# A gated cross-attention and ternary feed-forward layer: exponential taken from PSUM, P transposed by the DMA queue, scores in two row tiles

## The diff under test

ScalarE takes the exponential straight from PSUM, one instruction of 77 columns for each head, with minus the scaled maximum as bias; VectorE no longer subtracts. The high and low fp16 halves of P are made in SBUF before the transposition, and two DMA transposes a tile put them into `pt`. Scores of blocks 0 to 2 run as pairs of matmuls on 64 rows each, that write to different banks (block 3 stays whole); heads are reordered in the weights to suit. `expd` and `sc_prod` now count two parts of a tile (12 heads and 4). The loop works three pairs at once: scores of pair i, product with V of pair i-1, output projection of pair i-2. The sums of magnitudes are spread over 8 pairs, not 4, and the ternary chunks are made in pairs 8 to 15, with fp16 intermediates and two vector operands fewer.

```diff
-            def scores(i, s, to):
+            def score_pairs(i, s):
+                for t in range(DB - 1):
+                    for n, (a, b) in enumerate(QKV_ORDER):
+                        for k in range(2):
+                            rows, h0 = slice(2 * HD * k, 2 * HD * (k + 1)), SIDE * k + 2 * t
+                            last = nc.tensor.matmul(sc_ps[:, 512 * k + 2 * t * S:512 * k + 2 * (t + 1) * S],
+                                                    q[rows, a, t, s * P:(s + 1) * P], kd[rows, b, s, h0 * S:(h0 + 2) * S],
+                                                    start=(n == 0), stop=(n == 2))
+                return last
+            def score_fours(i, s):
+                for n, (a, b) in enumerate(QKV_ORDER):
+                    last = nc.tensor.matmul(sc_ps[:, 1024:1024 + HPB * S], q[:, a, DB - 1, s * P:(s + 1) * P],
+                                            kd[:, b, s, LAST * S:HS], start=(n == 0), stop=(n == 2))
+                return last
+            def scores(i, s, first=False):
                 nc.tensor.wait_ge(q_ready, 2 * i + 2)
-                for t in range(DB):
...
-                last.then_inc(sc_prod, 1)
+                if not first:
+                    nc.tensor.wait_ge(expd, 2 * (2 * i + s) - 1)
+                score_pairs(i, s).then_inc(sc_prod, 1)
+                if not first:
+                    nc.tensor.wait_ge(expd, 2 * (2 * i + s))
+                score_fours(i, s).then_inc(sc_prod, 1)
...
+                        def turn_p(i, s):
+                            sp.wait_ge(ph_hi, 2 * i + s + 1)
+                            if i:
+                                sp.wait_ge(pv_prod, 2 * i + s - 1)
+                            sp.dma_start_transpose(pt[:, s, 0].rearrange("p (j n) -> p j n", j=NJ), ph[:, s, 0]).then_inc(p_turned[s], 16)
+                            sp.wait_ge(ph_lo, 2 * i + s + 1)
+                            sp.dma_start_transpose(pt[:, s, 1].rearrange("p (j n) -> p j n", j=NJ), ph[:, s, 1]).then_inc(p_turned[s], 16)
...
+                        def ternarize(c):
+                            w = c // 8
+                            pool.wait_ge(w_in[c % 2], 16 * (c // 2) + 16)
+                            g.tensor_scalar(wt[:, c, :], wc[c % 2][:], thr[:, 0, w:w + 1], None, ALU.is_gt)
+                            if c:
+                                pool.wait_ge(w_done, c)
+                            g.tensor_scalar(wb[:], wc[c % 2][:], thr[:, 1, w:w + 1], None, ALU.is_lt).then_inc(w_cmp, 1)
+                            pool.wait_ge(w_cmp, c + 1)
+                            g.tensor_tensor(wt[:, c, :], wt[:, c, :], wb[:], ALU.subtract).then_inc(w_done, 1)
...
-                        def transpose_p(i, s, banks, final=False):
...
                         def weigh_v(i, s):
+                            pe.wait_ge(p_turned[s], 32 * i + 32)
...
+                        def turn(i, before=2, live=True, q_ahead=True, x_next=True, group=None, group_done=None, gammas=False):
+                            one, two = before >= 1, before >= 2
+                            if live and one:
+                                scores(i, 0)
+                            if two:
+                                transpose_o(i - 2, 1)
+                                project_o(i - 2, 0)
...
+                                weigh_v(i - 1, 0)
...
+                                project_o(i - 2, 1)
+                            if live:
+                                scores(i, 1)
...
+                                project_q(i + 1, 0, Q_BANKS[0])
...
+                                transpose_o(i - 1, 0)
+                                project_q(i + 1, 1, Q_BANKS[1])
+                                transpose_x(i + 2, 0, X_BANKS[0])
...
+                                transpose_x(i + 2, 1, X_BANKS[1])
...
+                                weigh_v(i - 1, 1)
...
-                        def exp(i, s):
-                            act.wait_ge(shifted, 2 * i + s + 1)
-                            a.activation(pr[:, s, 0:HS], pr[:, s, 0:HS], ACT.Exp, scale=esc[:]).then_inc(expd, 1)
+                        def exp(i, s, side):
+                            act.wait_ge(nb_ready, 2 * (2 * i + s) + side + 1)
+                            for h in range(*HEADS[side]):
+                                at = 512 * (h // SIDE) + (h % SIDE) * S
+                                last = a.activation(pr[:, s, h * S:(h + 1) * S], sc_ps[:, at:at + S], ACT.Exp,
+                                                    bias=nb[:, s, h:h + 1], scale=esc[:])
+                            last.then_inc(expd, 1)
-                        def p_high(i, s, banks):
...
+                        def p_high(i, s, first=False):
+                            act.wait_ge(expd, 2 * (2 * i + s) + 2)
+                            if not first:
+                                act.wait_ge(p_turned[s], 32 * i)
+                            a.mul(ph[:, s, 0, 0:HS], pr[:, s, :], P_SCALE).then_inc(ph_hi, 1)
...
-                        def shift_scores(i, s, banks=sc_ps):
...
+                        def maxima(i, s):
+                            for side, (h0, h1) in enumerate(HEADS):
+                                n = 2 * (2 * i + s) + side + 1
+                                to = mxs[:, s, h0:h1]
+                                dve.wait_ge(sc_prod, n)
+                                v.tensor_reduce(to.rearrange("p (k h) -> p k h", k=2) if side == 0 else to,
+                                                SC_GRID[side], AX.X, ALU.max).then_inc(maxd, 1)
+                                dve.wait_ge(maxd, n)
+                                v.tensor_scalar(nb[:, s, h0:h1], to, nesc[:], None, ALU.mult).then_inc(nb_ready, 1)
+                        def p_low(i, s):
+                            dve.wait_ge(ph_hi, 2 * i + s + 1)
+                            v.scalar_tensor_tensor(ph[:, s, 1, 0:HS], pr[:, s, :], P_SCALE, ph[:, s, 0, 0:HS],
+                                                   ALU.mult, ALU.subtract).then_inc(ph_lo, 1)
```

More of the change, by code:

```diff
@@ L52, in rows_of, with head_at @@
     return min(P, HS - P * j)
+SIDE = 6
+LAST = 2 * SIDE
+def head_at(t, r):
+    return SIDE * (r // 2) + 2 * t + r % 2 if t < DB - 1 else LAST + r
 def build(nc, x, ctx_t, wq_t, wk_t, wv_t, wo_t, w_ffn, lnw, lnb, gates, out):
@@ L265, in build, with kd_grid @@
                     "tanh_made", "maxima_in_a_row", "maximum_found", "maximum_spread"))
-                def kd_grid(part, h):
-                    return kd[HD * h:HD * (h + 1), part].rearrange("p b (t q s) -> p b t q s", t=DB, q=HPB)[:, :, :, h, :]
+                def kd_grid(part, r):
+                    rows = kd[HD * r:HD * (r + 1), part]
+                    pairs = rows[:, :, 0:LAST * S].rearrange("p b (k t q s) -> p b k t q s", k=2, t=DB - 1, q=2)
+                    fours = rows[:, :, LAST * S:HS].rearrange("p b (q s) -> p b q s", q=HPB)
+                    return pairs[:, :, r // 2, :, r % 2, :], fours[:, :, r, :]
                 def k_rows(h):
@@ L390, in _ @@
                         pe.wait_ge(xt_ready, 4)
-                        scores(0, 0, sc_ps)
+                        scores(0, 0, first=True)
                     @block.scalar
@@ L523, in build @@
             with run:
-                pr = sb(run, "pr", [P, 2, NJ * P])
+                pr = sb(run, "pr", [P, 2, HS])
+                ph = sb(run, "ph", [P, 2, 2, NJ * P], f16)
                 mxs = sb(run, "mxs", [P, 2, NH])
+                nb = sb(run, "nb", [P, 2, NH])
                 pt = sb(run, "pt", [P, 2, 2, NJ * P], f16)
@@ L534, in build @@
                 asum2 = sb(run, "asum2", [P, 2])
[L535 to L544, removed]
+                PW = 8
+                wb = sb(run, "wb", [P, CW], f16)
                 PV_BANKS = ((V1, T0), (X0, V0))
@@ L547, in build @@
                     "p a (h c) -> p a h c", h=8) for n in (3, 6)]
[L548 to L554, removed]
+                OT_BANKS = (V0, X0)
+                O_BANKS = (V0, T1)
+                Q_BANKS = (X0, V1)
+                X_BANKS = (T0, T1)
+                HEADS = ((0, LAST), (LAST, NH))
+                SC_GRID = (sc_ps[:, 0:1024].rearrange("p (k n) -> p k n", k=2)[:, :, 0:SIDE * S].rearrange("p k (h s) -> p k h s", h=SIDE),
+                           sc_ps[:, 1024:1024 + HPB * S].rearrange("p (h s) -> p h s", h=HPB))
+                (maxd, nb_ready, ph_hi, ph_lo, pad_zero, pv_prod, rcp, normed, ot_prod, ot_hi, ot_ready, o_prod, x_done,
+                 wo_hi, wo_lo, abs_done, asum_done, g_prod, tseq, thr_made, w_cmp, w_done) = (sem("a_" + n) for n in (
+                    "maxima", "exp_bias", "p_hi", "p_lo", "p_pad_zeroed",
                     "pv_product", "rcp_done", "o_normed", "ot_product", "ot_hi", "ot_ready", "o_product", "x_done",
-                    "wo_hi", "wo_lo", "abs_done", "abs_sums_added", "gamma_product", "threshold_seq", "thresholds_made", "w_compared", "w_done", "threshold_set", "pr_zeroed"))
```

(166 more changed lines are left out.)

231 lines of the change are left out of this document (42 added, 189 removed).

## The computation

```python
# x: (2, 2048, 512), context: (2, 77, 512), 16 heads of 32
def xattn(query, kv_source, w_q, w_k, w_v, w_o):
    q = (query @ w_q.T).reshape(B, T_q, 16, 32)
    k = (kv_source @ w_k.T).reshape(B, 77, 16, 32)
    v = (kv_source @ w_v.T).reshape(B, 77, 16, 32)
    attn = softmax(einsum('bqhd,bkhd->bhqk', q, k) * 32 ** -0.5, axis=-1)
    return einsum('bhqk,bkhd->bqhd', attn, v).reshape(B, T_q, 512) @ w_o.T

def ffn(x, W_fc, ln_w, ln_b, W_proj):          # hidden width 2048
    h = gelu(einsum('btd,hd->bth', x, absmean(W_fc)))       # absmean: weights to -1, 0, 1
    return einsum('bth,dh->btd', layernorm(h, ln_w, ln_b), absmean(W_proj))

x = x + tanh(g_xattn[0]) * xattn(layernorm(x), ctx_1024, ...)
x = x + tanh(g_ffn[0]) * ffn(layernorm(x), ...)
```

## Baseline

| | before |
|---|---|
| median of 3 runs | 870.02 us |
| profiled execution, its own time | 869.48 us |
| span in the trace | 867.4 us |
| TensorE busy | 824.8 us (95%) |
| VectorE busy | 735.7 us (85%) |
| ScalarE busy | 413.2 us (48%) |
| GpSimd busy | 405.2 us (47%) |
| mean granted TensorE clock | 0.992 of full speed |

### Profiler output for the unedited kernel

How to read it: one execution, slowest core, us unless ns; L and a number is a source line. 1 busy time by engine, 2 the same in 40 slices (tenths; PEclk the granted TensorE clock), 3 DMA queues, 4 the chain that set the end, 5 groups by cost and what they waited for, 6 DMA issues and landing times.

```text
span 867.4 us, 15796 instructions
## 1 busy us (share of the span) xinstructions
PE 824.8 (95%) x5872; PEld 502.2 (58%) x5872; DVE 735.7 (85%) x1058; ACT 413.2 (48%) x675; POOL 405.2 (47%) x304
## 2 busy tenths in 40 slices
PE   5889999999999999889999999999999999999996
PEld 4577788877777787634444544544544445445443
DVE  7799999999999989977869779699599698796895
ACT  3366564344444444445445365265355454552650
POOL 2320008988888600026536346256265364362471
PEclk9899999999999999999999999999999999999999
DMA  8057430211111000000001001000000010010001
GB/s 282 2 211 251 169 122 27 71 48 48 48 48 48 0 0 2 1 1 1 1 1 48 1 1 50 1 12 36 0 36 12 0 48 0 0 48 0 13 37 49
DMA packets 16546, 38.53 MB, mean 44 GB/s; under 512 B 1665, under 2 KB 2177, under 8 KB 16513
## 3 DMA queue, kind: packets, MB, share of 16 engines
q1 hardware_dynamic: 16512, 38.09, 12.4%
HBM read 29.69 MB, written 8.39 MB: 44 GB/s over the span
## 4 chain that ended last, share of the span: by engine, by line
PE 48%; ACT 3%; DVE 3%; issue 2%; DMA 0%; ACTq 0%; DVEq 0%; SPq 0%
PE R L1095 26%; PE Z L1084 19%; DVE gw L1199 2%; ACT gf L1162 2%; PE SB L1109 2%; ACT sq L1173 1%; PE SB L1076 1%; PE XB L1076 1%; ACT gw L1168 1%; DVE s L1204 1%; PE XB L1117 0%; DMA out<-ob 0%; DVE s L1207 0%; DVE ob L1236 0%; DVE g_st L136 0%
## 5 line engine op out<-in xcount | busy, mean ns | idle before, releaser
L1095 PE MATMUL R<-wt,gw 128*128 128x512 f16 x1024 | 236.6, 379 | 8.5 <-DVE gw L1199 8.5
L1050 POOL TENSOR_TENSOR s<-s,sq 128x512 f32<-128x512 f32 x112 | 159.3, 1422 | 133.4 <-ACT sq L1173 131.3
L1162 ACT ACTIVATE gf<-Z 128x512 f32<-128x512 f32 x128 | 75.7, 591 | 223.3 <-PE Z L1084 223.3
L1199 DVE SCALAR_TENSOR_TENSOR gw<-gf,wsc,gw 128x512 f16<-128x512 f32 x128 | 136.9, 1070 | 44.6 <-ACT gw L1168 44.2
L1095 PEld LDWEIGHTS R<-wt,gw 128*128 128x128 f16 x1024 | 99.6, 98 | 123.4 <-issue 12.5
L1207 DVE TENSOR_TENSOR s<-s,gf 128x512 f32<-128x512 f32 x112 | 150.5, 1344 | 0.0
L1084 PE MATMUL Z<-g_xt,wt 128*128 128x512 f16 x512 | 117.9, 379 | 1.1 <-PEq L562 1.1
L1084 PE MATMUL Z<-g_xt_odd,wt 128*128 128x512 f16 x512 | 117.7, 379 | 0.0
L1168 ACT ACTIVATE gw<-gf,wsc 128x512 f16<-128x512 f32 x128 | 92.5, 722 | 4.4
L681 PE MATMUL psum<-wo,ot 128*128 128x512 f16 x384 | 88.2, 379 | 6.7 <-DVE ot L852 6.7
L196 PE MATMUL psum<-xt,wq 128*128 128x256 f16 x768 | 91.4, 273 | 0.7 <-DVE pr L952 0.7
(11 more groups left out here) (148 smaller groups left out, 1114.1 us busy)
## 6 DMA issues: line engine op xcount, KB each, us to landing
xs<-x SPq DMA_DIRECT2D x16, 512.0 KB, 5.7
wt<-w_ffn SPq DMA_DIRECT2D x8, 1024.0 KB, 5.3
wc<-w_ffn SPq DMA_DIRECT2D x16, 512.0 KB, 3.3
out<-ob SPq DMA_DIRECT2D x32, 256.0 KB, 2.0
wt<-wk_t SPq DMA_DIRECT2D x1, 1024.0 KB, 6.0
wt<-wq_t SPq DMA_DIRECT2D x1, 1024.0 KB, 8.1
wt<-wv_t SPq DMA_DIRECT2D x1, 1024.0 KB, 11.1
wt<-wo_t SPq DMA_DIRECT2D x1, 1024.0 KB, 13.1
```

The costliest lines, as they stand in the source:

```text
L1050: g_.tensor_tensor(s12[:, 1], s12[:, 1], sq[:, h % 4], ALU.add).then_inc(s2_done, 1)
L1095: last = mm(R[tt][:, :], gw[:, a, h, tt * P:(tt + 1) * P], wpr[:, h, :], start=(h == 0 and a == 0), stop=(h == HB - 1 and a == 1))
L1162: a_.activation(gf[:, h % GR], Z[h % NZ][:, :], ACT.Gelu, scale=1.0 / X_SCALE).then_inc(gelu_done, 1)
L1199: v.scalar_tensor_tensor(gw[:, 1, h, :], gf[:, h % GR], wsc[:, h:h + 1], gw[:, 0, h, :], ALU.mult, ALU.subtract).then_inc(gw_ready, 1)
```

## Timing with the edit

New time over old: 1.055, so slower.

The changed kernel takes 917.71 us (median of four runs, 916.87 to 919.96), the kernel before 870.19 beside it; the ratio is 1.055, 95% interval 1.053 to 1.058. The profiled execution spans 916.8 us. These are the first parts of its page: engine totals, then the granted clock and the DMA share in 40 slices of 22.9 us.

The account below looks back on a forecast made before the run. TensorE was taken to bound the attention stage at 20.6 us a pair; a new period of 18 to 19.5 us over some 15 periods saves 16 to 39 us, likeliest 28, giving 842 us, 8 in 10 between 818 and 872.

Parts of the forecast that it names:

- its own work would fall from 20.6 to 17 to 18 us a pair: Attention stage: TensorE sets the pace at 20.6 us a pair and drops to 17 to 18 us.
- what the two were priced at: TensorE, attention stage: losing P's fp32 transposes saves 2.5 us a pair, side-by-side score halves up to 0.6 us a tile.
- VectorE, put at 17.5 us a turn: Attention stage: VectorE loses subtractions of 2 x 1.44 us, pays about 0.8 us for split maxima and biases, landing near 17.5.
- with that loop I put the period at 18 to 19.5 us: Attention stage: a pair takes 18 to 19.5 us, saving 16 to 39 us over some 15 periods.
- The exponentials of 77 columns were put at 0.25 us each: ScalarE: 16 exponentials take 4 us instead of 1.33, so 5.4 us more a pair, staying below 17 us.
- the loop was named: Attention stage: ScalarE sits in the loop scores, maximum, exponential, next scores; period put at 18 to 19.5 us.
- priced only as a neighbour: Attention stage: VectorE exceeds 17.5 us where P's low half, read from SBUF, meets GpSimd, busy 17.70 of 21 us.
- The ends about balance: Start and end of the attention stage: about no net cost, the later start of P's product hidden by the deeper pipeline.
- The slower case that the prediction named: Queue: four transposes a pair at 6 us without overlap make a pair 24 us, kernel near 921; slower overall had 0.16.

## Looking back

### Why the prediction was wrong

The kernel was forecast at 842 us and faster; it came out at 917.71, slower. The loss has three parts, by the traces: 2.7 us from the scores of pair 1 to those of pair 9 (turns 1 to 8; a turn is one pass of the loop, one pair's worth of work), 21.4 us from there to pair 15 (turns 9 to 14), and 25.3 us from the scores of pair 15 to the feed-forward stage.

The main cause, shown for the turns: the pace isn't set by an engine's work but by rings of waits. In turns 1 to 8, before GpSimd makes weights ternary, a ring over ScalarE, VectorE and TensorE takes 20 to 21 us, half of it in two sets of 16 small exponentials of 5 us. With one exponential for 12 heads and one for 4 in their place these eight turns fell from 166.1 to 136.0 us and the kernel from 917.7 to 884.2. In the turns where GpSimd makes weights ternary, a second ring (chunk load, two chunks, reciprocal deviations, scaling, P's low half, its transposition, next chunk load) takes 24.4 us; cutting GpSimd's passes to one of three (such a kernel leaves out the negative weights) brought turns 9 to 14 from 146.4 to 125.8 us. With the exponentials joined and GpSimd's reciprocal deviations made before its chunks, the kernel took 846.5 us, 2.6% faster than before the change. The end is a third matter, and only in part explained (below).

Point by point:

- That TensorE had set the pace before, and that its own work would fall from 20.6 to 17 to 18 us a pair, was right: once the rings were short it was busy for 17.00 of a turn's 17.0 us. Over turns 1 to 8 of that kernel, without the transposes of P and with the scores of two halves of the rows side by side, it was busy for 16.5 us a turn in place of 20.2; the 3.7 us are what the two were priced at (2.5 and 1.2). In the changed kernel the time saved is spent waiting: with the scores taken over whole rows again it took 919.5 us, 1.8 us more and within the noise. VectorE, put at 17.5 us a turn, was busy for 15.8.
- The step that failed is the period: "with that loop I put the period at 18 to 19.5 us". The exponentials of 77 columns were put at 0.25 us each, from two rows with 512 and 256 columns, and took 0.31 to 0.32, so 5.1 us a tile, not 4.0, and 7.5 us more a pair, not 5.4. The two rows give the length of one instruction; what counts in a run of them is the distance from one to the next. And the loop was named but not added up. It holds both tiles' exponentials one after the other, because VectorE's list has the low half of tile 0's P ahead of tile 1's maxima, and it closes through the low half of the output, the product with V, the normalisation and the low half of x. Turns 2 to 8 took 20.9 us.
- GpSimd was priced only as a neighbour that makes VectorE's pass longer. That exists, where the prediction looked for it: with the reciprocal deviations made before GpSimd's chunks, P's low half met its passes and took 2.9 to 3.1 us in place of 1.43 in five of six turns, and in the other one the two scalings of x took 3.42 us in place of 1.00. The Trainium skill, "SBUF — State Buffer", section "Who interferes with whom", says that a tensor_scalar of VectorE in a 2-port mode and GpSimd's instructions contend for one pair of SBUF ports, which one of them holds for a whole instruction; the 3.42 against 1.00 us agrees, though no row names the mode. The larger cost was the order of lists: the reciprocal deviations behind two chunks, and the chunk loads behind a transposition. Turns 9 to 14 lost 21.4 us against the kernel before. Putting the reciprocal deviations first gave back only 7.3 us, since the turn then ran into the first ring, at 23.2 us, with the longer low half of P in it.
- "The ends about balance" was wrong by 25.3 us: from pair 15's scores to the feed-forward stage it is 49.1 us, not 23.8. A pipeline one and a half pairs deeper has three more output projections and two more products with V left, 10.9 us of TensorE's work, and the start doesn't pay it back: pair 1's scores begin at 63.84 us in both kernels, because the first turns too wait for exponentials (with those joined it is 58.8). The end was 2.2 us shorter with one GpSimd pass of three, and 2.8 us shorter with a low half put ahead of layer-norm statistics, differences of single traces. With the exponentials joined and the reciprocal deviations first it is 39.6 us, 9.5 us shorter, so the two rings reach into it. How the rest splits between single waits and the lower clock stays open, and no run has a shallower pipeline.
- The slower case that the prediction named, DMA transposes of 6 us each that don't overlap, isn't what happened; that its 921 us lies near the 917.7 measured is chance. The transposes landed in 3.4 us (median), TensorE's long waits before the products with V were for the output's low half (42.3 us in all between 100 and 400 us), and the kernel with the exponentials joined and the reciprocal deviations first has the same transposes and, over turns 1 to 8, turns of 17.0 us.

### What to carry to other kernels

When a change takes work off the bounding engine, follow one turn of the new order until it comes back to where it began, through every engine's list and every queue, and add the durations: the longest such ring, not the largest sum of busy time, is the next bound. An instruction split in 16 is priced by the distance from one to the next, and counted as often as the ring passes it. In a balanced stage the cures hide each other: here joining the exponentials gained 33.5 us alone, putting GpSimd's reciprocal deviations first 7.3, and both 71, and a deeper pipeline moves work to its end, where it runs alone.

### What the runs showed of the hardware

- A DMA transposition of 128x1280 fp16 from SBUF to SBUF landed 3.4 us after its issue (median of 64). With them the kernel's packets rose from 16,546 to 100,519, 85,632 of them under 512 bytes.
- Waiting costs twice. The clock granted to TensorE was 1.00 where it was busy without a break and 0.92, 0.86 and 0.79 in the three parts of the changed kernel; the same 33 matmuls of the product with V, inside the ring, took 1.34 us at a granted clock of 1.00 after a wait of 2.69 us, and 2.26 us at 0.50, the lower of the two levels (1.2 GHz), after one of 2.97 us.
- 18 matmuls of 154 columns took 0.78 us in two row tiles of 64 rows that write to different banks, and 1.37 us over 128 rows.
- VectorE's low half of P (128x1232, one fp32 and one fp16 operand, all in SBUF) took 1.43 us alone and 2.9 to 3.1 us where it met a pass of GpSimd, and the kernel whose GpSimd had one pass of three showed 1.44 us in each turn.
